# Identity products ahead of nine waits of the first batch, and the convolution's bias products ahead of the wait for the image

**Profiler page.** The page is one execution under the profiler, slowest core; times in us unless marked ns, Lnnn a source line. Parts: engine busy times, 40 slices in busy tenths (PEclk is TensorE's granted clock), DMA queues, the critical chain, the costliest instruction groups (busy, mean ns, idle before and its releaser), DMA issues.

```text
span 2051.5 us, 42626 instructions
## 1 busy us (share of the span) xinstructions
PE 1937.3 (94%) x13921; PEld 1673.6 (82%) x13921; DVE 1746.2 (85%) x5645; ACT 1274.6 (62%) x2551; POOL 1038.1 (51%) x1239
## 2 busy tenths in 40 slices
PE   5789999999999999999999999999579999999996
PEld 4568888888888888888888888788469999989885
DVE  2568899999998999998999898899559999989886
ACT  2446665666656666566666665665247777777773
POOL 4122544455544555455554555454526656555554
PEclk8799999999999999999999999999779999999998
DMA  5652323322333223332233322221157778878774
GB/s 135 225 181 45 86 68 94 89 68 70 78 75 62 53 60 67 73 63 53 58 69 73 64 53 55 66 61 40 34 152 207 230 254 264 264 248 274 247 247 151
DMA packets 290957, 243.99 MB, mean 119 GB/s; under 512 B 162575, under 2 KB 242015, under 8 KB 290736
## 3 DMA queue, kind: packets, MB, share of 16 engines
q1 hardware_dynamic: 267200, 187.13, 34.7%
q0 software_dynamic: 17280, 31.84, 4.6%
q10 hardware_dynamic: 6256, 22.30, 2.8%
HBM read 115.92 MB, written 95.56 MB: 103 GB/s over the span
## 4 chain that ended last, share of the span: by engine, by line
PE 81%; DMA 5%; DVE 4%; issue 3%; ACT 3%; SPq 2%; POOL 2%; POOLq 0%; ACTq 0%; DVEq 0%
PE pvp L1287 11%; PE pvp L1293 10%; PE e_yp L1664 9%; PE mxp L1143 6%; PE stp L1259 6%; PE work L1193 6%; PE stp L1261 5%; PE work L1126 4%; DMA out<-f_cols 4%; PE work L1247 3%; PE work L1235 3%; PE work L1171 3%; PE e_hp L1654 2%; PE e_hp L1655 2%; PE e_hp L1656 2%
## 5 line engine op out<-in xcount | busy, mean ns | idle before, releaser
L1476 POOL DMA_INDIRECT token_rows<-res x284 | 307.2, 1082 | 232.2 <-DVE res L1610 162.3
L666 POOL DMA_INDIRECT expert_slots<-rows,slot_i x256 | 325.8, 1272 | 99.2 <-issue 90.6
L903 DVE TENSOR_REDUCE mxs<-mxp 128x1 f32<-128x512 f32 x512 | 338.2, 680 | 33.1 <-PE mxp L1143 32.4
L799 ACT ACTIVATE pT<-stp 128x512 f32<-128x512 f32 x512 | 288.0, 597 | 94.8 <-PE stp L1261 87.0
L1664 PEld LDWEIGHTS e_yp<-w2s,hid 128*128 128x128 f32 x2272 | 293.5, 191 | 19.5 <-ACT hid L1539 0.3
L1664 PE MATMUL e_yp<-w2s,hid 128*128 128x128 f32 x2272 | 299.7, 275 | 0.0
L1287 PEld LDWEIGHTS pvp<-va,pT 128*128 128x128 f32 x2048 | 251.5, 191 | 28.2 <-issue 15.6
L1539 ACT ACTIVATE hid<-e_hp,b1c 128x512 f32<-128x512 f32 x284 | 195.3, 688 | 114.5 <-PE e_hp L1656 106.9
L1287 PE MATMUL pvp<-va,pT 128*128 128x129 f32 x2048 | 264.2, 276 | 0.1
L1293 PE MATMUL pvp<-va,pT 128*128 128x129 f32 x2048 | 262.6, 274 | 0.0
L1293 PEld LDWEIGHTS pvp<-va,pT 128*128 128x128 f32 x2048 | 249.9, 191 | 7.2 <-issue 1.6
(11 more groups left out here) (261 smaller groups left out, 4206.3 us busy)
## 6 DMA issues: line engine op xcount, KB each, us to landing
w1p<-w_parts SPq DMA_DIRECT2D x71, 512.0 KB
expert_slots<-fill ACTq DMA_DIRECT2D x32, 660.0 KB, 4.2
e_rows<-expert_slots SPq DMA_DIRECT2D x71, 264.0 KB, 2.8
w2s<-in_w SPq DMA_DIRECT2D x71, 256.0 KB
xs<-in_x SPq DMA_DIRECT2D x64, 256.0 KB, 4.8
token_rows<-rows SPq DMA_DIRECT2D x32, 512.0 KB, 4.9
f_rows<-token_rows SPq DMA_DIRECT2D x32, 512.0 KB, 6.4
out<-f_cols SPq DMA_DIRECT2D x32, 512.0 KB, 7.3
```

What stands on the lines that cost most here:

```text
L666: g.indirect_dma_start(out=slots, out_offset=bass.IndirectOffsetOnAxis(ap=slot_i[k][:, t:t + 1], axis=0), in_=rows[k][:, t, :], in_offset= ...
L799: a.activation(pT[j][:, kt, :], stp[kt % 2][:], ACT.Exp).then_inc(s["exp_ready"], 1)
L903: v.reduce_max(mxs[:, qt, n % 2:n % 2 + 1], mxp[n % 2][:], AX).then_inc(s["mx_read"], 1)
L1476: g.indirect_dma_start(out=tokens, out_offset=bass.IndirectOffsetOnAxis(ap=res[n % 2][:, q, TOKEN:TOKEN + 1].bitcast(I32), axis=0), in_=re ...
```

**Timings so far.**

- time, median of 3 runs: 2056.28 us (2048.40 to 2062.31)
- span of the profiled execution: 2051.5 us
- busy: TensorE, VectorE, ScalarE, GpSimd: 94%, 85%, 62%, 51% of the span
- TensorE's part of the chain that ended last: 81%

**Task.**

```python
def conv_block(x):                      # x: B, C, H, W = 32, 128, 32, 32
    xn = channel_norm(x) * ln_w + ln_b
    bcdt = einsum('bchw,oc->bohw', xn, w_bcdt)             # 64 channels
    bcdt = grouped_conv3x3(bcdt, w_gw, groups=32)
    BC, dt = split(bcdt.reshape(B, 64, N), 2, axis=1)      # N = 1024
    AB = softmax(dt + A, axis=-1) * BC
    h = einsum('bcn,bsn->bcs', x, AB)
    y = einsum('bcs,bsn->bcn', h, BC)
    return einsum('bcn,oc->bon', y, w_out) + x

def attention(x):                       # x: B, 1024, 128, normalised rows
    q, k, v = lrelu(x @ Wq + bq), lrelu(x @ Wk + bk), lrelu(x @ Wv + bv)
    p = softmax(mask(q @ k.T / 8), axis=-1)
    return gamma * row_norm(p @ v + x) + beta

def experts(x):                         # all 32768 rows, 5120 places per expert
    e, prob = top1(softmax(x @ gate_w + gate_b))
    y = relu(x @ w1[e] + b1[e]) @ w2[e] + b2[e]            # 128 -> 512 -> 128
    return y * prob * kept

x = conv_block(x)
t = tokens(x)
t = t + attention(row_norm(t))
t = t + experts(row_norm(t))
```

**Modification.** In front of nine stages, each for one image only, TensorE computes 2 to 12 products of the identity with itself into a bank of PSUM whose next reader is a later stage that overwrites it; nothing reads their results. In the stage conv of image 0 the bias products move from behind the wait for the image to in front of it; they still stand behind the wait for the weights.

```diff
--- before.py
+++ after.py
@@ -41,6 +41,7 @@
 NSEG = B // SPAN * E
 FIRST = 16
 WARM = 24
+EARLY_WARM = {'bT_turn': 4, 'cd_turn': 10, 'h': 3, 'y': 5, 'mask': 11, 'u1_turn': 9, 'x_turn': 4, 'v': 2, ('mrow', 0): 12}
 FILL_ROWS = 10
 NFILL = E * CAP // (P * FILL_ROWS)
 FILL_STEP = 2
@@ -1144,6 +1145,9 @@
                    start=True, stop=True).then_inc(s["mx_done"], 1)
 
             def one(st, b, m, k):
+                if b == (1 if st == "x_turn" else 0):
+                    for _ in range(EARLY_WARM.get(st, 0)):
+                        mm(stp[1][:, 0:P], ident[:], ident[:], start=True, stop=True)
                 first = early(b, 1)
                 if st == "x_turn":
 
@@ -1181,12 +1185,12 @@
                 if st == "conv":
                     if first:
                         pe.wait_ge(s["taps_ready"], 2)
-                    pe.wait_ge(s["img_ready"], b + 1)
                     if first:
                         for h in range(2):
                             for d in range(4):
                                 last = mm(pvp[1][:, 256 + h:257 + h], wtap[:, h, d, :], cbias[:, h:h + 1], start=(d == 0), stop=(d == 3))
                         last.then_inc(s["conv_bias"], 1)
+                    pe.wait_ge(s["img_ready"], b + 1)
                     for h in range(2):
                         for d in range(4):
                             dr, dq = d // 2, d % 2
```

**Effect.** Run time stayed within half a per cent, down by 0.26%.

| | before | changed |
|---|---|---|
| time, median | 2056.34 us (20 runs) | 2051.26 us (20 runs) |
| lowest to highest | 2048.40 to 2064.66 us | 2044.81 to 2056.94 us |
| ratio to before, 95% interval | | 0.9974, 0.9963 to 0.9985 |
| span of the profiled execution | 2051.5 us | 2050.0 us |

The changed kernel is 5.1 us faster by the medians, 0.26%; by the interval of the ratio 3.1 to 7.6 us. The forecast was 11 us.

The account below looks back on a forecast made before the run. The prediction took the head of the kernel to be bound by a chain of dependent steps, with TensorE waiting and its clock low. Bias products 2.5 us plus clock 14.4 less 6 gave about 11 us: 2056 to 2045 us, range 2034 to 2058.

Parts of the forecast that it names:

- The bias products save about 2.5 us, all on the path: First convolution, first image: bias products run during the 2.53 us wait for the image, removing about 2.5 us.
- 60 identity products cost about 15 us and fit into 18 us of waits: Head of the program: at 0.24 us each at full clock, 60 products fit into TensorE's waits.
- the slow side that the prediction named: Clock stays low despite the products: 28 us stand in 18 us of waits, and the kernel takes about 2064 us.
- The clock saves 12.4 us in four stretches and 2 us in the first convolution, less 6 us: Head of the program: a clock held up by identity products saves 14.4 us, before 6 us are taken off.
- the 8.4 us net: Head of the program: the clock's 14.4 us saving less the 6 us allowance.
- the 6 us taken off: Allowance against the clock's saving: part of the work is off the chain, and late products can outlast their waits.
- The four stretches: From 40 to 90 us: 10.65, 7.99, 7.57 and 7.29 us of matmul work below full clock, forecast to save 12.4 us.
- What the start saves should reach the end nearly whole: After 90 us: TensorE works almost without a break, so the head's saving should last to the end.

**Why the prediction was wrong in size.**

The prediction had the direction and the time within its range (2045 us forecast, 2051.26 us measured), but twice the gain: 11 us forecast, 5.1 us measured (ratio 0.9974, interval 0.9963 to 0.9985). A second set of 12 runs gave 7.6 us (4.7 to 10.5 us by the interval of its ratio), also less than 11 us.

**The main cause.** What was gained is TensorE's clock in the head of the program, where the first image or two are under way, and the identity products gained it: alone, without the bias products moved, they took 6.6 us off the kernel (ratio 0.9968, interval 0.9958 to 0.9979). Moving the bias products alone took nothing off (ratio 1.0000, interval 0.9987 to 1.0014). What was missing against the forecast went in part to a wait that the prediction overlooked: cd_turn, the step behind the first convolution, also waits for a list of constants that GpSimd writes, and that list ends 25.0 us after TensorE's first product. In the kernel before that is 0.6 us ahead of cd_turn's start; in the changed kernel TensorE stood idle for 4.2 us until then in one trace and for 1.9 us in another. The wait could be read beforehand: the row of cd_turn's first product in the kernel before names ScalarE, which came last, but the row of its weight load names the list.

**"The bias products save about 2.5 us, all on the path": this step failed.** The wait for the image did go, and the convolution started 2.9 us earlier with the bias products moved alone, 3.8 us earlier with the whole change. But the path has a second branch that joins behind the convolution. cd_turn started 25.02 us after the first product in both traces of the changed kernel and in that of the bias products alone, against 25.60 us before. So the term was worth 0.6 us at cd_turn against that trace, and nothing a few stages on, at y: with the bias products moved alone y started at 32.35 us, before at 32.27 us. (The time alone would leave room for 2.5 us, a ratio of 0.9988, just inside the interval.) With that wait narrowed to the one matrix that cd_turn reads, in the changed kernel, cd_turn started at 23.36 us, ScalarE released it again, and the kernel took 9.0 us less than before (ratio 0.9956, interval 0.9940 to 0.9972). That interval overlaps with those of the changed kernel (0.9963 to 0.9985 and 0.9949 to 0.9977), so what the narrowed wait is worth at the end isn't shown.

**"60 identity products cost about 15 us and fit into 18 us of waits": right at the full clock, not below it.** Ahead of y five products took 1.28 us at a granted clock of 1.00 and 2.34 us at 0.50; the wait was 1.56 us. In the changed kernel's first trace the clock had fallen behind the gap in front of cd_turn, the products of h and y outlasted their waits, and y started 1.1 us later than before. With the bias products moved alone, where the clock had fallen too and no identity products stood, cd_turn to y took 7.33 us, against 6.67 us before and 8.34 us in that trace; so about 1.0 us of the 1.7 us lost there is the products' own. That is the slow side that the prediction named, in two of the nine places.

**"The clock saves 12.4 us in four stretches and 2 us in the first convolution, less 6 us": the mechanism was right, the 8.4 us net lie at the upper end of what was measured.** The identity products alone gained 6.6 us, 4.3 to 8.6 us by the interval; the 6 us taken off were an allowance that no row gave, so that the net term comes this near is in part luck. The four stretches are those from 40 to 90 us. The first convolution gave none of its 2 us dependably: 5.41 and 6.76 us in two executions of the changed kernel, 5.56 us before, and 6.64 us in an execution of the kernel before with the wait narrowed. The rest depends on whether the clock, once up, stays up. Where it did, with the identity products alone (1.00 in the records from 26 to 90 us), or nearly did, in the second trace of the changed kernel (it fell once, to 0.50 from 62 to 64 us), the third image's cd_turn came 11 to 11.5 us earlier than before, more than the 8.4 us. Where it fell three times behind the first convolution, in the changed kernel's first trace (0.54 from 36 to 46 us, 0.66 from 66 to 76 us, 0.51 from 86 to 88 us), it came 4.0 us earlier. Of the 7.05 us between the two traces of the changed kernel, 2.5 us were there when y of the first image started and 4.5 us came behind it, 1.4 us of them in the second image's convolution (5.14 against 3.73 us). The profiled execution of that first trace took 2051.72 us, near the median of 2051.26 us; that of the second trace took 2041.08 us, the lowest of its 12 runs. So the first trace is that of a middling execution, and the second that of the best one.

The Trainium skill, "TensorE: Matmul & The Clock Gate", Part 1, says that the number of slow products at the start of one kernel differs from run to run. The two traces of the changed kernel agree: the bias products, behind the same work, took 1.84 us in one and 3.41 us in the other.

**"What the start saves should reach the end nearly whole": held as far as the traces can show it.** From the third image's cd_turn to the end the kernel took 1924.87 us before and 1924.76 us after, and 1923.61 to 1927.66 us in the traces of the variants, longer or shorter without regard to how much the head had gained. That scatter of 4 us is as large as the gain in the first trace, so one pair of traces doesn't show it to the microsecond. Nor did TensorE work without a break right behind 90 us: from 100 to 140 us of the trace of the kernel before it was busy for 33.6 of 40 us.

**What stays open.** The idle gap in front of cd_turn and the fall of the clock go together: in eight traces it held behind gaps of 0 to 1.9 us and fell behind gaps of 3.0 to 5.1 us. Filling the gap with 16 more identity products kept the clock at 1.00 there, but took only 1.8 us off the median of the changed kernel, with intervals that overlap (0.9932 to 0.9965 against 0.9949 to 0.9977). How much of the missing 6 us of the median is this fall, and how much the later one around the second image's convolution, the runs don't separate; between the two traces of the changed kernel the later part was the larger, 4.5 us of 7.05 us.

**What to carry to other kernels.**

The row of a product names the releaser that came last, though the row of its weight load can name another, as it did here. Before a step on the path is made earlier, read for the step that joins it when its other inputs were ready, setup work above all, for their slack is the most that can be gained (here 0.6 us in one execution and 1.6 us in another, of a term of 2.5 us). Products that only keep the clock up are sized for the full clock and cost nearly twice that when the clock is down (1.28 and 2.34 us here), so the places behind a gap that can't be closed are where they hurt. And a gain that hangs on the clock is taken from several executions: one trace showed 4 us of it and another of the same kernel 11 us.

**What the runs showed of the hardware.**

The granted clock in the records reads 1.00 from the start of the trace, but the first products are slow: the eight transposes of the first image took 1.95 us in the kernel before, as long as those of the second image at 0.50. In the changed kernel's first trace those of the second image took 1.20 us, with the clock at 0.95 over the stretch from 46 to 56 us. The rows of the kernel before:

```profile
...
11.83 1.95 PE L1126 MATMUL work<-ident,xs 128*128 128x128 f32 x8
...
45.90 1.95 PE L1126 MATMUL work<-ident,xs 128*128 128x128 f32 x8 [1.42 <-DVE t L974]
...
```

and of the changed one, the second image:

```profile
...
49.08 1.20 PE L1127 MATMUL work<-ident,xs 128*128 128x128 f32 x8 [0.33 <-DVE t L975]
...
```

So at the start, ahead of the first change of the clock, the durations decide. The Trainium skill, "TensorE: Matmul & The Clock Gate", Part 1, warns that the clock's events in a trace are not to be fully trusted, and asks for a cross-check of the throttled time; here the durations served as a check.

The clock also fell in the changed kernel's first trace at about 26 us, after 1.84 us of bias products of one column and 0.75 us of idling, and rose again about 4 us later, within the first convolution; this is why that convolution took 5.41 us although the clock had been up just before it (the bias products' 1.84 us against 3.54 us in the kernel before):

```profile
...
24.00:26.00 2.00, 1.25 (x12) 1.16 (x12) 0.00 (x0) 1.87 (x4) 1.66 (x4) 1.00 1.20 244
26.00:28.00 2.00, 2.00 (x6) 1.68 (x7) 0.00 (x0) 0.00 (x0) 1.89 (x3) 0.63 1.03 417
28.00:30.00 2.00, 2.00 (x6) 1.55 (x6) 0.00 (x0) 0.00 (x0) 1.83 (x4) 0.52 1.19 272
30.00:32.00 2.00, 2.00 (x15) 1.84 (x14) 0.53 (x3) 0.00 (x0) 1.76 (x5) 1.00 0.14 16
...
```
